# Two head-row buffers and another instruction order in the cross-attention steps

### Which function is being tuned?

```python
# x: (2, 1024, 256), ctx: (2, 77, 256)
def self_attention(X):                       # 16 heads of 64
    Q, K, V, G = split(X @ W_in + b_in)
    d2 = q2[..., :, None] + k2[..., None, :] - 2.0 * einsum('hbtd,hbsd->hbts', Q, K)
    W = power(1e-4 + sqrt(maximum(d2, 0.0)), -2)
    W = W / (1e-4 + sum(W, -1))
    H = G * einsum('hbts,hbse->hbte', W, V)
    return concat_heads(H) @ W_out + b_out
def cross_attention(X, ctx, mask):           # 16 heads of 16, 77 keys
    q, k, v = X @ Wq.T + bq, ctx @ Wk.T + bk, ctx @ Wv.T + bv
    return softmax(q @ k.T / 4 + mask * -1e9) @ v @ Wo.T + bo
def experts(X):                              # 8 experts, two of them per row, width 704
    y = rmsnorm(X) * rms_w
    vals, idx = top_k(y @ gate_w.T, 2)
    return sum over the two of softmax(vals) * (silu(y @ W1.T) * (y @ W2.T)) @ W3.T
x = x + self_attention(layernorm(x))
x = x + cross_attention(layernorm(x), ctx, mask)
x = x + experts(layernorm(x))
```

### Which lines change?

It gives the head rows two buffers (the old qk and the old g_r, now halves of one tensor), loads even tiles into the one and odd tiles into the other with a semaphore each, and asks for tile i once the matmuls of tile i-2 are through. The loop on TensorE holds two steps, that on SyncE is written out. On TensorE the head matmuls, the turns, the weights-times-values matmuls (x_values) and the logits are interleaved in another order, and the last logits matmul is parted from the first three. On VectorE within a step best_two and the query copy move up, the copy of the weights and the expert input move behind the query copy, the first maximum comes right after the first mask, and residual comes ahead of copy_gates.

```diff
@@ -136,7 +136,8 @@
         wvg_hi = sb("wvg_hi", [P, DC, 2, P], F32R)
         wvg_lo = sb("wvg_lo", [P, DC, 2, P], F32R)
         b_pair = sb("b_pair", [P, 4, QP])
-        qk = sb("qk", [P, T])
+        head_rows = sb("head_rows", [P, 2, T])
+        qk, g_r = head_rows[:, 0], head_rows[:, 1]
         qk_sq = sb("qk_sq", [P, T])
         k_sq = sb("k_sq", [P, T])
         q_hi = sb("q_hi", [P, T], F32R)
@@ -152,7 +153,6 @@
         wts = sb("wts", [P, 2, SB, T])
         o_raw = sb("o_raw", [P, T])
         rinv = sb("rinv", [P, T])
-        g_r = sb("g_r", [P, T])
         q32, k32, q_sq, v_t = qk, norms, qk_sq, qk_sq
         acc_w = v_aug[:].rearrange("p a b t -> p a (b t)")
         v_pair = g_r[:].rearrange("p (b d) -> p b d", d=P)
@@ -171,7 +171,7 @@
         v_blk = raw[:, :, 0:XSLOT[-1] * (XD + 1)].rearrange("p b (s d) -> p b s d", d=XD + 1)
         gate_sb = sb("gate_sb", [P, DC, E])
 
-        h_tile = qk[:].rearrange("p (q t) -> p q t", t=P)
+        h_tile = head_rows[:].rearrange("p s (q t) -> p s q t", t=P)
         x1s = k_sq[:, 0:D]
         x2s = k_sq[:, D:2 * D]
         st2 = sb("st2", [P, 2, 6])
@@ -366,14 +366,18 @@
             sp.wait_ge(S_.addb_ok, NA * PAIRS)
             sp.dma_start(rc, r_consts).then_inc(S_.rc_in, 16)
             sp.dma_start(w_o, w_out.rearrange("(q p) n -> p q n", p=P)).then_inc(S_.wo_in, 16)
-            def load_tile(i):
+            def tile_rows(i):
                 src = h_t.rearrange("(b q) p t -> b p q t", b=B)[bass.ds((i >> 3) & 1, 1), :, :, bass.ds((i & 7) * P, P)]
-                sp.dma_start(h_tile, src.rearrange("b p q t -> p (b q) t")).then_inc(S_.ht_in, 16)
+                return src.rearrange("b p q t -> p (b q) t")
+
+            def load_tile(src, par):
+                sp.dma_start(h_tile[:, par], src).then_inc((S_.ht_in, S_.ht_odd)[par], 16)
 
             def store_rows(i):
                 sp.wait_ge(S_.x_in, 16)
                 sp.wait_ge(S_.y_ok, i + 1)
                 sp.dma_start(y_rows[bass.ds(i * P, P)], y_n).then_inc(S_.yr_out, 16)
+                sp.wait_ge(S_.x_in, 16)
                 sp.wait_ge(S_.base_ok, i + 1)
                 base_rows = x_sb[:, bass.ds(i, 1), :].rearrange("p a d -> p (a d)")
                 sp.dma_start(acc[bass.ds(i * P, P)], base_rows).then_inc(S_.ab_out, 16)
@@ -389,18 +393,18 @@
             sp.wait_ge(S_.split_ok, PAIRS)
             sp.wait_ge(S_.sqq_ok, PAIRS)
             sp.wait_ge(S_.h_out, 16 * PAIRS // B)
-            load_tile(0)
+            load_tile(tile_rows(0), 0)
             store_pair(PAIRS - 1)
-            for i in range(1, 4):
-                sp.wait_ge(S_.y_mm, i)
-                load_tile(i)
+            load_tile(tile_rows(1), 1)
+            for i in range(2, 4):
+                sp.wait_ge(S_.y_mm, i - 1)
+                load_tile(tile_rows(i), i % 2)
             load_expert(0, 0)
             sp.wait_ge(S_.h_out, 16 * PAIRS)
-            with sp.Fori(4, NT) as i:
+            for i in range(4, NT):
                 store_rows(i - 4)
-                sp.wait_ge(S_.x_in, 16)
-                sp.wait_ge(S_.y_mm, i)
-                load_tile(i)
+                sp.wait_ge(S_.y_mm, i - 1)
+                load_tile(tile_rows(i), i % 2)
             sp.wait_ge(S_.e_in, 64)
             load_expert(1, 1)
             for i in range(NT - 4, NT):
@@ -644,16 +648,16 @@
 
             bank_a, bank_b, bank_x = ps_o[:, 0:512], ps_o[:, 512:1024], ps_s[:, 1, 512:1024]
 
-            def attn_out(i, q0, q1, n):
+            def attn_out(i, par, q0, q1, n):
                 if q0 == 0:
                     if n == 0:
                         pe.wait_ge(S_.oraw_ok, PAIRS)
                         pe.wait_ge(S_.wo_in, 16)
                     else:
                         pe.wait_ge(S_.x1_ok, i)
-                    pe.wait_ge(S_.ht_in, 16 * (i + 1))
+                    pe.wait_ge((S_.ht_in, S_.ht_odd)[par], 16 * ((i >> 1) + 1))
                 for q in range(q0, q1):
-                    mm = pe.matmul(bank_a[:, 0:D], h_tile[:, q, :], w_o[:, q, :], start=q == 0, stop=q == H // 2 - 1)
+                    mm = pe.matmul(bank_a[:, 0:D], h_tile[:, par, q, :], w_o[:, q, :], start=q == 0, stop=q == H // 2 - 1)
                 if q1 == H // 2:
                     mm.then_inc(S_.y_mm, 1)
 
@@ -675,14 +679,14 @@
                                        start=cc == 0, stop=cc == DC - 1)
                 mm.then_inc(S_.q_mm, 1)
 
-            def logits(i, n):
+            def logits(i, n, m0, m1):
                 pe.wait_ge(S_.qt_ok, i + 1)
                 if n == 0:
                     pe.wait_ge(S_.kv_ok, 1)
                     pe.wait_ge(S_.max_ok, NB * PAIRS)
                 else:
                     pe.wait_ge(S_.l_ok, 3 * i)
-                for m, (bank, at, h, heads) in enumerate(LOGITS):
+                for m, (bank, at, h, heads) in enumerate(LOGITS[m0:m1], m0):
                     c, h0 = h // HPC, h % HPC
                     rhs = k_blk[:, bass.ds(((i >> 3) & 1) * DC + c, 1), h0:h0 + heads, :].rearrange("p a h k -> p (a h k)")
                     at = (bank % 2) * HALF + at * KC
@@ -746,48 +750,56 @@
                     mm = pe.matmul(bank_b[:, 0:E], y_tile[:, c, :], gate_sb[:, c, :], start=c == 0, stop=c == DC - 1)
                 mm.then_inc(S_.gl_mm, 1)
 
-            def step(t, n, s1=True, s2=True, s3=True, s4=True):
-
-                def woven(q, h0, h1):
+            def step(t, n, par=0, s1=True, s2=True, s3=True, s4=True):
+
+                def heads(q0, q1):
                     if s1:
-                        attn_out(t, q, q + 1, n)
+                        attn_out(t, par, q0, q1, n)
+
+                def sums(j0, j1):
                     if s3:
-                        x_values(t - 2, h0, h1, n - 2)
+                        x_values(t - 2, j0, j1, n - 2)
 
                 if s3:
                     turn_p(t - 2, 0, n - 2)
+                heads(0, 1)
+                if s3:
                     turn_p(t - 2, 1, n - 2)
                 if s2:
                     turn_x(t - 1, n - 1)
-                woven(0, 0, 1)
                 if s3:
                     turn_p(t - 2, 2, n - 2)
-                woven(1, 1, 3)
+                heads(1, 2)
                 if s2:
                     query(t - 1)
-                woven(2, 3, 5)
+                sums(0, 2)
+                heads(2, 3)
+                sums(2, 4)
                 if s2:
-                    logits(t - 1, n - 1)
-                woven(3, 5, 7)
-                woven(4, 7, 8)
-                woven(5, 8, 10)
-                if s1:
-                    attn_out(t, 6, 7, n)
+                    logits(t - 1, n - 1, 0, 3)
+                sums(4, 5)
+                if s2:
+                    logits(t - 1, n - 1, 3, 4)
+                sums(5, 7)
+                heads(3, 4)
+                sums(7, 10)
+                heads(4, 6)
                 if s4:
                     turn_y(t - 3, s2)
-                if s1:
-                    attn_out(t, 7, 8, n)
+                heads(6, 7)
                 if s3:
                     turn_o(t - 2)
+                heads(7, 8)
                 if s4:
                     gates(t - 3)
                 if s3:
                     x_out(t - 2)
 
             for t in range(4):
-                step(t, t, s2=t >= 1, s3=t >= 2, s4=t >= 3)
-            with pe.Fori(4, NT) as t:
-                step(t, 4)
+                step(t, t, t % 2, s2=t >= 1, s3=t >= 2, s4=t >= 3)
+            with pe.Fori(2, NT // 2) as k:
+                for par in range(2):
+                    step(2 * k + par, 4, par)
             for t in range(NT, NT + 3):
                 step(t, 4, s1=False, s2=t <= NT, s3=t <= NT + 1)
 
@@ -1207,8 +1219,8 @@
                     dve.tensor_reduce(lmax[:, h:h + heads], lg[:, h:h + heads, :], AX.X, ALU.max).then_inc(S_.lmax_ok, 1)
 
                 mask(0)
+                largest(0)
                 mask(1)
-                largest(0)
                 mask(2)
                 largest(1)
                 largest(2)
@@ -1278,16 +1290,16 @@
             def step(t, n, s1=True, s2=True, s3=True, s4=True, s5=True):
                 if s2:
                     copy_xt(t - 1)
+                if s5:
+                    best_two(t - 4)
+                if s4:
+                    norm_x2(t - 3, n - 3)
+                if s2:
+                    copy_xq(t - 1)
                 if s3:
                     probs_t(t - 2, n - 2)
                 if s4:
-                    norm_x2(t - 3, n - 3)
-                if s4:
                     expert_in(t - 3, n - 3)
-                if s2:
-                    copy_xq(t - 1)
-                if s5:
-                    best_two(t - 4)
                 if s2:
                     mask_max(t - 1, n - 1)
                 if s3:
@@ -1296,10 +1308,10 @@
                     copy_y(t - 3)
                 if s3:
                     copy_o(t - 2)
+                if s1:
+                    residual(t, n)
```

(6 more changed lines are left out.)

### Where does the old version spend its time?

One profiled execution on the slowest core, in us unless ns is written; L12 is line 12 of the kernel. 1 busy time (PEld: TensorE's weight loads), 2 busy tenths in 40 slices (PEclk: granted clock), 3 DMA queues, 4 the chain that ended last, 5 costly groups with the idle time before them and its releaser, 6 DMA issues.

```text
span 1518.9 us, 23050 instructions
## 1 busy us (share of the span) xinstructions
PE 1380.4 (91%) x7209; PEld 874.1 (58%) x7210; DVE 992.4 (65%) x1479; ACT 933.9 (61%) x710; POOL 605.3 (40%) x516
## 2 busy tenths in 40 slices
PE   6899999999999999999998748888873999999995
PEld 4555555555555555555554426777762666666664
DVE  7978888888888888888887636766766312222120
ACT  1789999999999999999999703323230222222221
POOL 5344464446444644464443322222221233333331
PEclk9999999999999999999999869999995999999998
DMA  4000000000000000000001043111120143313322
GB/s 147 14 1 15 28 21 20 14 28 21 21 14 28 21 21 14 28 21 21 7 14 27 9 137 109 58 49 55 48 92 17 25 142 88 88 29 90 85 34 70
DMA packets 68828, 67.23 MB, mean 44 GB/s; under 512 B 6752, under 2 KB 61280, under 8 KB 68768
## 3 DMA queue, kind: packets, MB, share of 16 engines
q1 hardware_dynamic: 61504, 56.91, 11.6%
q0 software_dynamic: 7296, 9.97, 3.9%
HBM read 49.03 MB, written 19.92 MB: 45 GB/s over the span
## 4 chain that ended last, share of the span: by engine, by line
PE 76%; DVE 7%; issue 6%; DMA 5%; ACT 3%; POOL 1%; SPq 0%; DVEq 0%; POOLq 0%; ACTq 0%
PE ps_s L564 14%; PE ps_s L826 13%; PE ps_o L579 12%; PE ps_p L467 9%; PE ps_o L851 7%; DMA qk<-h_t 4%; PE ps_o L656 4%; PE ps_s L467 3%; PE ps_s L689 2%; DVE wts L1030 2%; PE ps_s L717 2%; PE ps_s L511 2%; PE ps_p L592 2%; PE ps_p L839 2%; ACT wts L1537 2%
## 5 line engine op out<-in xcount | busy, mean ns | idle before, releaser
L1692 POOL TENSOR_TENSOR v_aug<-v_aug,wts 128x1024 f32<-128x1024 f32 x96 | 232.8, 2425 | 348.1 <-DVE v_aug L1019 347.7
L1030 DVE TENSOR_SCALAR wts<-ps_s,k 128x1024 f32<-128x1024 f32 x240 | 297.0, 1279 | 91.0 <-PE ps_s L564 83.3
L1531 ACT ACTIVATE wts<-wts 128x4096 f32<-128x4096 f32 (+1 forms) x80 | 230.3, 2932 | 54.0 <-DVE wts L1030 32.8
L579 PE MATMUL ps_o<-wts,g_r 128*64 128x512 f32 x1024 | 250.0, 611 | 3.6 <-ACT wts L1539 3.6
L1537 ACT ACTIVATE wts<-wts,eps_d 128x2048 f32<-128x2048 f32 (+1 forms) x96 | 246.2, 2564 | 0.2
L1539 ACT ACTIVATE wts<-wts 128x2048 f32<-128x2048 f32 (+1 forms) x96 | 238.4, 2484 | 3.0
L1451 DVE TENSOR_TENSOR wts<-rinv,ps_s 128x352 f32<-128x352 f32 x76 | 39.6, 521 | 254.3 <-ACT rinv L1609 171.2
L826 PE MATMUL ps_s<-wts,qk 128*128 x608 | 198.4, 470 | 3.2 <-issue 2.3
L826 PEld LDWEIGHTS ps_s<-wts,qk 128*128 128x128 f32 x608 | 110.7, 192 | 65.1 <-issue 17.5
L1609 ACT ACTIVATE rinv<-ps_s 128x352 f32<-128x352 f32 x76 | 35.2, 463 | 176.7 <-PE ps_s L826 176.7
L579 PEld LDWEIGHTS ps_o<-wts,g_r 128*64 128x64 f32 x1024 | 63.2, 137 | 120.5 <-issue 114.8
(11 more groups left out here) (241 smaller groups left out, 2348.9 us busy)
## 6 DMA issues: line engine op xcount, KB each, us to landing
wts<-in_w SPq DMA_DIRECT2D x16, 704.0 KB, 5.4
raw<-in_w_in SPq DMA_DIRECT2D x64, 128.0 KB, 2.2
h_t<-o_raw SPq DMA_DIRECT2D x16, 512.0 KB, 2.7
qk<-h_t SPq DMA_DIRECT2D x16, 512.0 KB, 4.0
wts<-in_w SPq DMA_DIRECT2D x8, 640.0 KB, 7.1
acc<-wts SPq DMA_DIRECT2D x17, 128.0 KB, 1.7
wts<-in_x SPq DMA_DIRECT2D x2, 1024.0 KB, 5.9
wts<-in_x SPq DMA_DIRECT2D x1, 2048.0 KB, 9.1
```

Of the source, the lines that this page charges most:

```text
L579: mm = pe.matmul(ps_o[r, t], v_pair[:, b, r], wts[:, h, b, t], start=b == 0, stop=b == SB - 1)
L1030: dve.tensor_scalar(wts[:, h, b, :], ps_s[:, h, :], k2[:, 2 * b + h:2 * b + h + 1], 0.0, ALU.add, ALU.max).then_inc(S_.max_ok, 1)
L1531: act.activation(chunk(start, end), chunk(start, end), ACT.Sqrt).then_inc(S_.sqrt_ok, 1)
L1692: pool.tensor_tensor(acc_w[:, 0], acc_w[:, 0], wts[:, 0, b], ALU.add).then_inc(S_.add_ok, 1)
```

### How fast was the old version?

| | before |
|---|---|
| median of 3 runs | 1525.02 us (1517.99 to 1526.75) |
| the profiled execution, its own time | 1520.82 us |
| its span in the profile | 1518.9 us |
| TensorE (PE) busy | 1380.4 us, 91% |
| VectorE (DVE) busy | 992.4 us, 65% |
| ScalarE (ACT) busy | 933.9 us, 61% |
| GpSimd (POOL) busy | 605.3 us, 40% |

### What was expected?

The prediction took TensorE's 12.64 us busy per step as the floor, VectorE close behind. A 13.2 us step gains 1.3 us on 13 steps, 17 us, plus 4 us from the first steps: 21 us, so 1504 us, range 1494 to 1515.

### Faster or slower?

Run time went down by 2.4%.

The changed kernel takes 1488.47 us (median of 4, 1485.64 to 1490.76) where the kernel before takes 1525.88 us (median of 4, 1517.99 to 1526.76): the ratio is 0.9763, 95% interval 0.9732 to 0.9794, 37.4 us faster. The profiled spans are 1518.9 and 1483.8 us, 35.1 us apart.

The account below looks back on a forecast made before the run.

Parts of the forecast that it names:

- The floor of 12.64 us: Cross-attention pipeline: TensorE's busy time of 12.64 us per steady step was taken as the least a step could take.
- the 1.85 us that stood idle: TensorE in a steady step of 14.49 us: gaps of 1.85 us in all, beside 12.64 us busy.
- The transfer: Head rows' load before the first head matmul: the second buffer takes it off the path, freeing 0.54 us per steady step.
- The query copy: On VectorE, behind the expert input that waits 1.75 us for ScalarE: moving it ahead brings logits and mask sooner.
- The norm's wait: TensorE before the turn of the normed rows: a head and turned weights put ahead should hide most of 0.85 us.
- The first steps: Start of the cross-attention pipeline: the second buffer frees more transfer wait there than in steady steps, 4 us in all.
- The prediction's 6.5 us for the twelve steady steps: Transfer wait in the kernel before: 12 steady steps were said to explain only 6.5 of 19.7 us waited in all.
- The way to slower: VectorE: expert input ahead of the mask waits bare for ScalarE, adding 0.4 us per step, about 1530 us; slower 0.03.

### Why the prediction missed on the size

The kernel was forecast to get faster, to 1504 us within 1494 to 1515, and it took 1488.47 us, a ratio of 0.9763: the gain was 37.4 us instead of 21.

**The main cause.** A step of the cross-attention pipeline has a leg that is a bare chain: from the turn of the normed rows (their transposing on TensorE) to the logits. The change cut it from 5.06 to 3.25 us, 1.81 of the 2.24 us between the steps compared; the way from the logits to the next turn, on which VectorE runs almost without a pause, fell only from 9.42 to 8.99. The mean step fell from 14.59 to 12.23 us, and twelve of them give 28.3 of the 35.1 us between the profiles.

Four things must end before the last instruction of that leg. The transfer of the head rows delays the first head, and through it both the query on TensorE and, by way of ScalarE's queue, the expert input. The expert input waits for ScalarE ahead of the query copy. The matmuls that TensorE ran ahead of the query let it start 2.7 us after the turn; now it starts after 0.95. And the copy of the weights feeds the fifth block of values, which stood ahead of the logits: this was no wait before, but one of 0.80 us as soon as VectorE alone had its new order. With all four out of the way the leg is 3.25 us. That the leg sets the step is shown by putting one VectorE operation back, the expert input ahead of the query copy: the leg was 4.94 us, a step at the full granted clock 13.92 us (the mean 14.35), and the kernel took 1517.50 us, a ratio of 0.9957 instead of 0.9763.

**The floor of 12.64 us was the step that failed.** The prediction took TensorE's busy time per step as the least that a step could take, and set the likeliest step at 13.2 us above it. The measured step is 12.23 us, below the floor, with the same matmuls. The busy time is no fixed amount of work: it is 12.64 us in the step before and 144.91 / 12 = 12.08 after. A pair of head matmuls is booked as 0.60 us, but when work follows at once the next one starts 0.43 to 0.46 us after it, and the rest is overlap. Behind the last group ahead of a gap that tail lies bare and is counted as busy. This reading of the 0.56 us is argued; what bears it out is that with the expert input put first, in the same TensorE order and with one gap of 1.5 us more, a step at the full clock is booked at 12.27 us, where the changed kernel's are booked at 12.10 to 12.15 (the last one at 11.67). So the true room was larger than the 1.85 us that stood idle, and the changed kernel all but fills it: 12.15 us are booked busy in a step of 12.24. The floor explains 0.56 of the 0.97 us by which the step was mis-sized; the other 0.41 is that the new orders with the buffers closed the gaps nearly to the end, where half a microsecond of them was expected to stay. The Trainium skill says on the page "Perfetto Trace Analysis", section "Tensor Engine Instruction (MATMUL, LD_WEIGHTS)", that the end of a TensorE instruction in the profile is estimated and not observed, and in the section "Identifying the Most-Contended Engine" that matmul busy share is no good measure of the distance to the roofline. The trace agrees: 12.64 us busy in one step of before, 12.24 us for a whole step after.

**The transfer: right by itself, wrong as a term of a sum.** It was said to free 0.54 us per steady step. That was the wait of one step; the mean of the twelve is 0.67, and with the two buffers alone the mean step fell by 0.70 us and the kernel took 1514.02 us (ratio 0.9895). But the terms were added up as if the order's gain came on top by itself. With both orders and one buffer the mean step was 15.13 us and the kernel took 1530.19 us, no gain: the next load is issued 10.43 us after the first head and the next first head starts 3.93 us later, and these 14.36 us are no shorter than before. With two buffers and one engine's order alone the steps were 14.00 us, also no gain over the buffers alone. Buffers alone gave 0.70 us per step against the mean before, the orders alone made it 0.54 longer (in part by a granted clock of 0.94), all together gave 2.36: the parts are not terms of a sum but members of a maximum.

**The query copy: named, but not sized.** The prediction saw that the copy stood behind an expert input that waits 1.75 us for ScalarE, and left to it no more than the rest of the idle time, 0.46 us. In the kernel before, that order held the copy up by 0.1 us only, as the query itself ended late; once the other waits are gone it is worth far more. Putting only it back cost 2.1 us per step (of which 0.4 us came from three steps at a granted clock near 0.89). Only the second buffer cost more to take away again, 2.9 us per step.

**The norm's wait: right.** A head and a block of turned weights were to hide most of 0.85 us; the wait was 0.17 us in the step shown. It is not a term of its own, though: the way from the logits to the next turn fell by 0.43 us only. In the steps compared it was 9.34 to 9.56 us in all runs with two buffers and the old VectorE order behind the logits (9.42 before) and 8.98 to 9.09 in those with the new one, so it belongs to VectorE's order. In the trace 0.21 us of it lie between the first mask and the reciprocal and 0.16 between there and the norm; which moves do it wasn't tried.

**The first steps: near in number, by luck.** 4 us were expected, because the second buffer was to free more of the transfer's wait there than in the steady steps; 3.3 us were measured. But the second load still stands behind a store: its rows came 15.2 us after the first head before and 14.4 after, and the waits for the transfer in the first four tiles grew from 11.7 to 13.7 us, as the new order meets them earlier. Up to the turn of step 2 only 0.2 us were gained. The gain came behind it: 3.1 of the 3.3 us lie between the turns of steps 2 and 4, where the transfer had been waited for 1.2 us, and the rest is most likely what shortened the steady steps too, which wasn't tried. The prediction's 6.5 us for the twelve steady steps were 8.0. The remaining 3.5 us between the profiles, ahead of the first head and behind step 16, have no cause shown here.

**The way to slower** (the expert input's wait lies bare ahead of the mask) didn't come: in the changed kernel the expert input starts at 1063.78, 0.2 us after the logits did, and the mask waits for the logits.

### What carries over to other kernels?

In a software pipeline of several engines, look for the leg of the step that is a bare chain, and list everything that must end before its last instruction can start, also what merely stands ahead of it in some engine's queue. Removing the last wait gains only the distance to the next one; the gain comes when all go, so judge the parts of such a change together, and don't add up their idle times. Don't take TensorE's busy time as the floor of a step.

### What did the runs show that was not expected?

The granted clock can fall behind a modest gap, and not each time. With the expert input put ahead of the query copy again, nine steps ran at a granted clock of 1.00 and took 13.9 us, and three with nearly the same waits took 15.6 us at a clock of 0.89. In one of these three TensorE stood still for 1.57 us until the logits started at 1002.54; the clock read 1.00 until 1003, 0.50 from 1004 to 1006 (1.2 GHz instead of 2.4), and 1.00 again from 1007 on. The other nine stood still for 1.5 us as well and kept 1.00; what sets the three apart is not shown. With one buffer, where TensorE stands 2.1 to 2.7 us per step, the mean was 0.94. The kernel before, with its gaps below 1.3 us, and the changed kernel stayed at 1.00 in these steps.
